# A fused attention and feed-forward kernel on eight cores: its first part is rearranged, and one load near its end moves with it

## The chip, the cores and the metric

The kernel runs on the 8 cores of one Trainium2 chip. Each core has a matrix engine (PE, TensorE), a vector engine (DVE), an activation engine (ACT), GpSimd (POOL) and a sync engine (SP) that only issues transfers; 16 DMA engines per core move the data. The cores work on separate tokens and never talk to each other. The time is that of the slowest core, in microseconds (us); lower is better.

## The reference

The input is x of 4 x 4096 tokens with 2048 values each. In short:

```
xn = layernorm(x)                                   # per token, no weights
qkv = per 64-wide channel c: xn[c] @ Wqkv[c] + b    # 32 channels, 64x192 each
attn = softmax over channels of q . k / 8, per token and per feature d
s = (attn applied to v) @ Wout + bout
g = silu( silu(xn @ w_gate * s_gate) * (xn @ w_up * s_up) @ w_down * s_down )
out = x + s * g                                     # w_*: int8, 2048 x 8192 and back
```

The scores have one entry per pair of channels and per feature (32 x 32 x 64 per token), so the attention is elementwise work for DVE (products, maxima, sums) and ACT (exponentials), not matrix work. The feed-forward part is matrix work.

## The kernel before, in words

A core has 2048 tokens: 16 parts of 128 tokens (`ti` 0 to 15) in 4 tiles of 512 (`tt`). x of a part is loaded in full precision (1 MB), DVE computes its statistics (`stats`, four `bn_stats` of 0.6 us and two small steps), ACT normalizes it (`norm`) into a bf16 buffer of 128 x 2048, PE transposes it in four steps of four small matmuls, and each step's result is evicted from PSUM into `xn`. The parts of tile 0 come first (`transpose`, `evict_t`). The other 48 transposing steps (`transpose7`, `evict_t7`, steps v of 16 to 63) share one PSUM bank, `pb[7]`: a step waits for the eviction of the one ahead of it, on ACT.

PE's program is a written-out list of 6144 **steps**. In the first 4096 steps PE does 256 units of the gate and up products (`gate_up`, 16 steps of two 512-column matmuls each; L1001 and L1003), in the rest 256 blocks of the down product (`down`, 8 steps of two matmuls, L1037). The step number S orders the work of every engine: each engine's loop runs over S, or over groups with a step of their own, and puts its other work where tables say. Nothing is timed; where an engine reaches a piece whose input is missing, it waits, and all that stands behind it waits too.

- Tile 0's q, k, v: 48 chunks x (`Q_STEP`, from step 4, 1.25 per step). PE multiplies a chunk into one of four banks, ACT evicts the even ones and DVE the odd ones into four rooms of `fin` (`stage`), and after every fourth chunk SP writes the room to DRAM (`spill`, twelve for tile 0, four of which also go to `qkv`). Room f%4 is free for spill f's chunks when spill f-4 has landed (`d_st`).
- The attention runs in 256 groups t of 8 per 64 tokens. Group t stands at step `base(t)`, which starts at `G0` and grows by `PITCH`. On DVE: `multiply` (L817, q times k), `subtract` (L826), then for the group before it three halvings (`halve_first`, L834), and `weigh` (L874) for the one three before. On ACT: `exp_group` (L650) at base+12, `recip` at base+50. On PE: `sums` at base+48 (L1051) and `project` later (L1071).
- `ln_step(ti)` says at which step part ti of tiles 1 to 3 has its statistics and transposes.
- From step 4096 each of the 16 groups `gr` of blocks gives four output pieces n. ACT evicts them (`evict_down`), DVE multiplies by s and adds x (`final`, L750 and L753), SP writes them (`store_y`). s of group gr is loaded from DRAM by `load_sfin(gr)` (L463; `fin<-s_d`) into one of two rooms. In the same stretch SP brings the fused activations of the next tile back into `xn` in quarters of 2 MB (`load_fuse`, L454; `xn<-fuse_d`), for the blocks b0 = 51, 55, 59 and 63 of each 64.

SP's order is what its loop says:

```
if jg == 3 and b0 % 4 == 3 and tt < 3:
    load_fuse(tt + 1, q)
gr = b0 // 16
if b0 % 16 == 12 and gr < 12:
    ...
    load_sfin(gr)
```

Of the kernel before, what the change touches and what calls it, by code (L numbers as in the profile page):

```python
# [6 lines left out]
F32 = mybir.dt.float32  # L7
# [7 lines left out]
CH = 16  # L15
# [84 lines left out]
G0 = 60  # L100
PITCH = [(0, 22.3), (560, 21.9), (2448, 22.7), (4096, 23.4)]
# [59 lines left out]
L_0 = 44  # L161
TR_0 = 32
TR_D = 7
L_D = 29


def ln_step(ti):
    k = ti - 4
    return L_0 + L_D * k if k < 4 else STEPS * NBH + 12 + 40 * (k - 4)

# [27 lines left out]
TR_T = table(LAST, lambda v: ln_step(v // 4) + TR_0 + TR_D * (v % 4), range(16, 64))  # L198
TRE_T = table(LAST, lambda v: ln_step(v // 4) + TR_0 + 2 + TR_D * (v % 4), range(16, 64))
# [9 lines left out]
def build_program():  # L209
# [19 lines left out]
    with ExitStack() as ctx:  # L229
# [39 lines left out]
        e_f32 = E_b[:].bitcast(F32)  # L269
        fin_bf = fin[:].bitcast(BF16)  # L270
# [6 lines left out]
        def x_room(ti):  # L277
            if ti < 4:
                return e_f32[:, ti * 2048:(ti + 1) * 2048]
            return fin[:, 2048:4096] if ti % 2 == 0 else e_f32[:, 5 * 2048:6 * 2048]  # L280

# [21 lines left out]
        d_x = [sem(f"d_x{i}") for i in range(6)]  # L303
# [68 lines left out]
        def sync_engine(e):  # L372
            def load_x(ti):
                if ti == 4:
                    e.wait_ge(d_st[2], st_count(2, 11))
                    e.wait_ge(d_st[3], st_count(3, 11))
                if ti >= 6:
                    e.wait_ge(a_ln, 4 * (ti - 1))
                r = ti if ti < 4 else 4 + ti % 2
                e.dma_start(out=x_room(ti), in_=x_tm[ti * 128:(ti + 1) * 128, :]).then_inc(d_x[r], 16)  # L380
# [106 lines left out]
            for ti in range(4):  # L487
                load_x(ti)
            for f in range(12):
                spill(f)  # L490
                if f == 3:
                    load_k_first()
            load_v_first()
            load_x(4)
            load_x(5)
            n_sub = n_v = 2
            for S in range(NSLOT * STEPS + 64):
                u, c = S // STEPS, S % STEPS
                for ti in LN_T[S]:
                    if ti + 2 < 16:  # L500
# [18 lines left out]
                if u >= NU and c in (0, 8):  # L519
# [5 lines left out]
                    if b0 % 16 == 12 and gr < 12:  # L525
# [175 lines left out]
        def vector_engine(e):  # L701
            e.memset(eps_c[:], float(EPS)).then_inc(v_const, 1)

            def stats(ti):
                b = ti % 2
                e.wait_ge(d_x[ti if ti < 4 else 4 + ti % 2], 16 * (1 if ti < 4 else (ti - 4) // 2 + 1))
                if ti >= 2:
                    e.wait_ge(a_ln, 4 * (ti - 1))
                for c in range(4):
                    e.bn_stats(bst[:, b * 24 + c * 6:b * 24 + c * 6 + 6],  # L710
                               x_room(ti)[:, c * 512:(c + 1) * 512]).then_inc(v_bn, 1)
                e.bn_aggr(mv[:, 2 * b:2 * b + 2],
                          bst[:, b * 24:(b + 1) * 24])._wait_ge(v_bn, 6 * ti + 4).then_inc(v_bn, 1)
                e.tensor_scalar_mul(nmean[:, b:b + 1], mv[:, 2 * b:2 * b + 1],
                                    -1.0)._wait_ge(v_bn, 6 * ti + 5).then_inc(v_bn, 1)
# [176 lines left out]
            while n_q < N_X and Q_STEP[n_q] < G0 - 4:  # L892
                evict_q(n_q)
                n_q += 2
            q_max(0, 0)
            n_fuse = n_fin = 0
            n_ln = 4
            n_l3 = n_max = 0
            for t in range(NG + 4):
# [10 lines left out]
                if t < NG:  # L910
                    while n_q < N_X and Q_STEP[n_q] <= S + 2:
                        evict_q(n_q)
                        n_q += 2
                    subtract(t)
                    while n_q < N_X and Q_STEP[n_q] <= S + 6:
                        evict_q(n_q)
                        n_q += 2
# [38 lines left out]
        def tensor_engine(e):  # L956
# [40 lines left out]
            def gate_up(u, c):  # L997
                tt = UNITS[u][1]
                w = (wgu_of(u) % 2) * 4096
                rv = xn[:, tt * 8192 + c * TT:tt * 8192 + (c + 1) * TT]  # L1000
                e.matmul(pb[2 * (u % 2)][:, 0:TT], wring[:, w + c * 128:w + (c + 1) * 128], rv,  # L1001
                         start=(c == 0), stop=(c == CH - 1))
                o = e.matmul(pb[2 * (u % 2) + 1][:, 0:TT], wring[:, w + (CH + c) * 128:w + (CH + c + 1) * 128], rv,  # L1003
                             start=(c == 0), stop=(c == CH - 1))
                if c == CH - 1:
# [206 lines left out]
```

## Time and profile before

| what | us |
|---|---|
| median of 3 runs | 3010.47 |
| the three runs | 3008.93, 3010.47, 3119.94 |
| the profiled execution | 3014.74 |
| its span on the slowest core, number 2 | 3013.2 |
| spans of the eight cores | 2988.5 to 3013.2 |

The span is from the first to the last instruction of the slowest core; the execution took 1.5 us more. All times below are us from the start of that span, on core 2 unless another is named. A row of the timeline gives start, duration, engine, source line, operation, output<-input, shapes, the count, and in brackets how long the engine stood idle before and what ended that.

### The profile page before, as it was taken

What the parts mean: (1) busy time and instruction counts of PE and PEld (TensorE: products, weight loads), DVE (VectorE), ACT (ScalarE), POOL (GpSimd) and SP (SyncE); (2) the same over time, 40 slices, a digit from 0 to 9 for tenths busy, and PEclk for the clock granted to TensorE, in tenths of its full rate; (3) what the DMA queues carried; (4) which work ended last, traced back from release to release, by engine and by line L of the source; (5) the groups of instructions that cost most, each with busy time, mean ns of one, the idle gap of its engine ahead of it and who ended that gap; (6) DMA issues with size and microseconds to landing.
All of it is one profiled execution on the core that took longest, in us unless ns stands there. A gap on an engine that the chain in (4) does not pass through costs nothing.

```text
span 3013.2 us, 40873 instructions; the slowest of 8 cores (2988.5 to 3013.2 us)
## 1 busy us (share of the span) xinstructions
PE 2908.7 (97%) x14496; PEld 1315.8 (44%) x14496; DVE 2665.3 (88%) x2594; ACT 2145.1 (71%) x2127; POOL 474.8 (16%) x680
## 2 busy tenths in 40 slices
PE   5799899999999999999999999999999998998999
PEld 2344344444444444444444444444444443443444
DVE  4799889999999999999999999999998997997922
ACT  5789788898899889888788888874444544554411
POOL 0010011111111111111111111112221221221210
PEclk9999999999999999999999999999999999999999
DMA  8666467777766677666666665579899899989675
GB/s 238 218 181 182 123 164 196 180 187 174 173 171 165 155 169 175 162 150 148 147 139 154 140 155 144 136 239 274 247 271 306 246 271 302 258 235 320 194 222 200
DMA packets 242439, 595.77 MB, mean 198 GB/s; under 512 B 19648, under 2 KB 111808, under 8 KB 226752
## 3 DMA queue, kind: packets, MB, share of 16 engines
q0 software_dynamic: 97056, 400.09, 52.0%
q1 hardware_dynamic: 144464, 192.97, 20.6%
q8 instruction: 120, 1.97, 0.3%
q14 instruction: 79, 0.65, 0.1%
q10 hardware_dynamic: 720, 0.10, 0.0%
HBM read 225.05 MB, written 83.89 MB: 103 GB/s over the span
## 4 chain that ended last, share of the span: by engine, by line
PE 80%; DMA 8%; ACT 6%; DVE 4%; issue 3%; SPq 1%; DVEq 0%; ACTq 0%; POOLq 0%
PE pb L1001 26%; PE pb L1003 26%; PE pb L1037 22%; DMA fin<-s_d 3%; PE pb L1071 3%; DMA y_fm<-fin 2%; ACT E_b L650 2%; PE pb L1051 2%; PE pb L994 1%; DVE E_b L826 1%; DVE E_b L817 1%; DMA fuse_d<-gs 1%; DVE z L834 0%; DMA wring<-wgu_pk 0%; ACT us L615 0%
## 5 line engine op out<-in xcount | busy, mean ns | idle before, releaser
L1001 PE MATMUL pb<-xn,wring 128*128 128x512 bf16 x4096 | 1564.2, 382 | 3.5 <-ACT us L615 1.4
L1003 PE MATMUL pb<-xn,wring 128*128 128x512 bf16 x4096 | 1563.1, 382 | 0.0
L650 ACT ACTIVATE E_b<-E_b 128x4096 bf16<-128x4096 bf16 x256 | 924.0, 3609 | 45.3 <-DVE E_b L826 44.6
L1001 PEld LDWEIGHTS pb<-xn,wring 128*128 128x128 bf16 x4096 | 401.3, 98 | 497.2 <-issue 56.8
L1003 PEld LDWEIGHTS pb<-xn,wring 128*128 128x128 bf16 x4096 | 402.3, 98 | 449.3 <-issue 8.5
L817 DVE TENSOR_TENSOR E_b<-qkv 128x4096 bf16<-128x4096 bf16 x256 | 585.1, 2285 | 11.1 <-PE pb L1071 10.8
L874 DVE TENSOR_TENSOR E_b<-E_b,u_b 128x4096 bf16<-128x4096 bf16 x256 | 585.1, 2286 | 0.1
L826 DVE TENSOR_TENSOR E_b<-E_b,smax 128x4096 bf16<-128x4096 bf16 x256 | 585.1, 2285 | 0.1
L1037 PE MATMUL pb<-xn,wring 128*128 128x512 bf16 x2320 | 521.8, 382 | 0.0
L1037 PE MATMUL pb<-xn,wqkv_b 128*128 128x512 bf16 x1776 | 398.2, 380 | 1.6 <-ACT us L615 1.6
L834 DVE TENSOR_TENSOR z<-E_b 128x2048 bf16<-128x2048 bf16 x256 | 312.4, 1220 | 83.5 <-ACT E_b L650 83.5
L1142 POOL DMA_DIRECT2D E_b<-E_b x256 | 227.7, 890 | 878.2 <-DVE E_b L874 828.4
L1037 PEld LDWEIGHTS pb<-xn,wring 128*128 128x128 bf16 x2320 | 224.1, 98 | 270.9 <-issue 14.8
L642 ACT ACTIVATE lnz<-pb 128x128 f32<-128x128 f32 x256 | 71.0, 277 | 343.2 <-PE pb L1051 341.9
L613 ACT ACTIVATE gs<-pb,sg_c 128x512 bf16<-128x512 f32 x256 | 174.2, 681 | 166.6 <-PE pb L1003 120.2
L1037 PEld LDWEIGHTS pb<-xn,wqkv_b 128*128 128x128 bf16 x1776 | 171.1, 98 | 207.8 <-issue 10.7
L843 DVE TENSOR_TENSOR z<-z 128x1024 bf16<-128x1024 bf16 x256 | 175.5, 686 | 0.3 <-DVE z L834 0.3
L615 ACT ACTIVATE us<-pb,su_c 128x512 bf16<-128x512 f32 x256 | 174.3, 681 | 0.0
L620 ACT ACT_TABLE_LOAD x128 | 164.2, 1283 | 2.4
L1136 POOL DMA_DIRECT2D wring<-wd_pk x145 | 79.5, 548 | 420.2 <-PE pb L1037 380.3
L1125 POOL DMA_DIRECT2D wring<-wgu_pk x86 | 48.0, 558 | 614.2 <-PE pb L1003 598.1
L620 ACT ACTIVATE gs<-gs 128x1024 bf16<-128x1024 bf16 x128 | 135.3, 1057 | 1.4
(68 smaller groups left out, 1743.8 us busy)
## 6 DMA issues: line engine op xcount, KB each, us to landing
E_b<-E_b POOLq DMA_DIRECT2D x328, 512.0 KB, 5.8
wring<-wgu_pk POOLq DMA_DIRECT2D x88, 1024.0 KB, 5.6
wring<-wd_pk POOLq DMA_DIRECT2D x145, 512.0 KB, 5.3
wqkv_b<-wd_pk POOLq DMA_DIRECT2D x111, 512.0 KB, 5.8
fuse_d<-gs SPq DMA_DIRECT2D x128, 256.0 KB, 5.0
xn<-fuse_d SPq DMA_DIRECT2D x16, 2048.0 KB, 14.4
qkv<-qkv_d SPq DMA_DIRECT2D x124, 256.0 KB, 6.8
qkv_d<-fin SPq DMA_DIRECT2D x48, 512.0 KB, 5.6
```

Source lines behind the costliest of these rows:

```text
L615: e.activation(us[:, o:o + TT], pb[2 * (u % 2) + 1][:, 0:TT], AF.Identity, scale=su_c[:, m:m + 1]).then_inc(a_cp, 1)
L620: e.activation(pair, pair, AF.Silu)._wait_ge(a_cp, 4 * (k + 1)).then_inc(a_silu, 1)
L650: e.activation(ev, ev, AF.Exp)._wait_ge(v_msub, t + 1).then_inc(a_exp, 1)
L817: e.tensor_tensor(ev, q4, k4, ALU.mult).then_inc(v_S, 1)
L826: e.tensor_tensor(ev, ev, m4, ALU.subtract)._wait_ge(v_S, t + 1).then_inc(v_msub, 1)
L834: e.tensor_tensor(l1, ev[:, :, 0:1024], ev[:, :, 1024:2048], ALU.add)._wait_ge(a_exp, t + 1).then_inc(v_l1, 1)
L843: o = e.tensor_tensor(l2, l1[:, :, 0:512], l1[:, :, 512:1024], ALU.add)
L874: e.tensor_tensor(ev, ev, u4, ALU.mult)._wait_ge(v_u, t + 1).then_inc(v_uE, 1)
L1001: e.matmul(pb[2 * (u % 2)][:, 0:TT], wring[:, w + c * 128:w + (c + 1) * 128], rv, start=(c == 0), stop=(c == CH - 1))
L1003: o = e.matmul(pb[2 * (u % 2) + 1][:, 0:TT], wring[:, w + (CH + c) * 128:w + (CH + c + 1) * 128], rv, start=(c == 0), stop=(c == CH - 1))
L1037: o = e.matmul(pb[jj][:, 0:TT], w[:, mi * 128:(mi + 1) * 128], xn[:, q * 8192 + mi * TT:q * 8192 + (mi + 1) * TT], start=(q == 0 and mi == ...
L1142: e.dma_start(out=E_b[:, b:b + 2048], in_=E_b[:, b + 2048:b + 4096], accum_op=ALU.add).then_inc(d_acc[ROOM[t]], 16)
```

## The change

Nine things change, all of them places or sizes:

1. x of parts 4 to 7 is loaded at once behind parts 0 to 3, into rooms of `xn` that later tiles fill, each with a semaphore of its own. Part 4's load waits on SP until the first gate/up weights have landed (`d_w0`), part 5's until Wqkv has (`d_wqkv`). Parts 8 and 9 take the places where 4 and 5 were loaded.
2. x of part 0 comes in two halves, and the first two `bn_stats` need the first half only.
3. `load_k_first` (k for the first two sets of 64 tokens) stands behind the eighth spill, not the fourth.
4. PE does the first unit for the first two parts' 256 tokens behind the third part's transposes, then transposes part 3, then does the other 256 columns.
5. DVE takes part 4's statistics ahead of all its chunk evictions and spreads part 5's over them; all 24 evictions now stand ahead of `k_high`.
6. `G0` 60 becomes 50, and `PITCH` changes: 23.5 (was 22.3) up to step 540, then 21.9, then 22.6 and 23.3 (were 22.7 and 23.4). Group 0 stands 10 steps earlier, group 8 at the same step, groups 25 to 64 15 steps later, group 255 one step later.
7. `ln_step`: parts 4 to 7 at 32, 64, 96, 128 (were 44, 73, 102, 131), parts 8 to 15 from 168 every 43 (was from 204 every 40).
8. The four transposing steps of a part stand 8 steps apart (parts 4 to 7) or 10 (parts 8 to 15); they stood 7 apart.
9. `load_sfin(gr)` moves from block 16 gr + 12 to block 16 gr + 2.

The diff, cut to what is spoken of:

```diff
-G0 = 60
-PITCH = [(0, 22.3), (560, 21.9), (2448, 22.7), (4096, 23.4)]
+G0 = 50
+PITCH = [(0, 23.5), (540, 21.9), (2448, 22.6), (4096, 23.3)]
...
-    return L_0 + L_D * k if k < 4 else STEPS * NBH + 12 + 40 * (k - 4)
+    return L_0 + L_D * k if k < 4 else L_0 + 4 * L_D + 8 + 43 * (k - 4)
+
+def tr_step(v):
+    return ln_step(v // 4) + TR_0 + (8 if v < 32 else 10) * (v % 4)
...
         def x_room(ti):
             if ti < 4:
                 return e_f32[:, ti * 2048:(ti + 1) * 2048]
+            if ti < 8:
+                return xn_f32[:, ti * 2048:(ti + 1) * 2048]
...
             def load_x(ti):
                 if ti == 4:
+                    e.wait_ge(d_w[0], 16)
+                if ti == 5:
+                    e.wait_ge(d_wqkv, 16)
+                if ti == 8:
                     e.wait_ge(d_st[2], st_count(2, 11))
                     e.wait_ge(d_st[3], st_count(3, 11))
...
-            for ti in range(4):
+            for ti in range(8):
                 load_x(ti)
             for f in range(12):
                 spill(f)
-                if f == 3:
+                if f == 7:
                     load_k_first()
             load_v_first()
-            load_x(4)
-            load_x(5)
+            load_x(8)
+            load_x(9)
...
-                    if b0 % 16 == 12 and gr < 12:
+                    if b0 % 16 == 2 and gr < 12:
...
             evict_t(2)
             evict_t(3)
-            n_q = 1
-            while n_q < N_X and Q_STEP[n_q] < G0 - 16:
-                evict_q(n_q)
-                n_q += 2
+            stats(4)
+            for i in range(N_X // 2):
+                evict_q(2 * i + 1)
+                if i % 3 == 2 and i < 18:
+                    stats_part(5, i // 3)
             k_high(0, 0)
             k_low(0, 0)
...
-            for ti in range(4):
+            for ti in range(3):
                 transpose(ti)
+            e.wait_ge(d_w[0], 16)
+            e.wait_ge(a_xt, 4)
+            e.wait_ge(v_xt, 4)
+            for c in range(CH):
+                gate_up(0, c, 0, 256)
+            transpose(3)
```

Three places in the order. First SP's queue near step 4500, at the end of the first tile of the down product; `y_fm<-fin` and `fin<-x_fm` are an output piece and the next x piece, `qkv<-qkv_d` the next tokens' q, k and v. Before:

```order
L401 DMA qkv<-qkv_d 64x2x1024 x2
L421 DMA qkv<-qkv_d 128x1024
L454 DMA xn<-fuse_d 128x8192 x2
L463 DMA fin<-s_d 128x8x256
L426 DMA qkv<-qkv_d 128x1024
L454 DMA xn<-fuse_d 128x8192
```

and with the change, the same stretch from the load of s on:

```order
L481 DMA fin<-s_d 128x8x256
L502 DMA y_fm<-fin 128x512
L490 DMA fin<-x_fm 128x512
L472 DMA xn<-fuse_d 128x8192
L502 DMA y_fm<-fin 128x512
L490 DMA fin<-x_fm 128x512
L502 DMA y_fm<-fin 128x512
L490 DMA fin<-x_fm 128x512
L419 DMA qkv<-qkv_d 64x2x1024 x2
L439 DMA qkv<-qkv_d 128x1024
L472 DMA xn<-fuse_d 128x8192 x3
```

The load of s stood behind three of the four 2 MB quarters and now stands ahead of all four.

Second, SP's first transfers. Before:

```order
L380 DMA E_b<-x_tm 128x2048 x4
L391 DMA qkv_d<-fin 128x8x256 [waits a_q,v_q] x4
L401 DMA qkv<-qkv_d 64x2x1024 [waits d_st0,d_st1,d_st2,d_st3]
L401 DMA qkv<-qkv_d 64x2x1024 x3
L391 DMA qkv_d<-fin 128x8x256 [waits a_q,v_q]
L395 DMA qkv<-fin 128x2x256
```

and with the change:

```order
L395 DMA E_b<-x_tm 128x1024
L396 DMA E_b<-x_tm 128x1024
L398 DMA E_b<-x_tm 128x2048 x3
L398 DMA xn<-x_tm 128x2048 [waits d_w0]
L398 DMA xn<-x_tm 128x2048 [waits d_wqkv]
L398 DMA xn<-x_tm 128x2048 x2
L409 DMA qkv_d<-fin 128x8x256 [waits a_q,v_q] x5
L413 DMA qkv<-fin 128x2x256
```

Four loads of x now stand ahead of the first spill, and the fifth spill no longer waits for the first four to land.

Third, ACT around the first exponential (`E_b<-E_b`); `gs<-pb` and `us<-pb` evict a unit, `gs<-gs` is its silu, `xn<-pb` a transposing step's eviction. Before:

```order
L568 ACTIVATE fin<-fin,nb,rstd 128x2048 [waits p_t,d_st0,d_st1,a_ln]
L613 ACTIVATE gs<-pb,sg_c 128x512 [waits p_ffn]
L615 ACTIVATE us<-pb,su_c 128x512
L620 ACTIVATE gs<-gs 128x1024 [waits a_cp]
L650 ACTIVATE E_b<-E_b 128x4096 [waits v_msub]
L594 ACTIVATE xn<-pb 128x4x128 [waits p_7]
```

and with the change:

```order
L586 ACTIVATE fin<-xn,nb,rstd 128x2048 [waits p_t,d_st0,d_st1,a_ln]
L631 ACTIVATE gs<-pb,sg_c 128x512 [waits p_ffn]
L633 ACTIVATE us<-pb,su_c 128x512
L668 ACTIVATE E_b<-E_b 128x4096 [waits v_msub]
L631 ACTIVATE gs<-pb,sg_c 128x512 [waits p_ffn]
L633 ACTIVATE us<-pb,su_c 128x512
L638 ACTIVATE gs<-gs 128x1024 [waits a_cp]
L612 ACTIVATE xn<-pb 128x4x128 [waits p_7] x2
```

Between the first exponential and the eviction of the first late transposing step there now stand a unit's eviction and a silu.

## Rows read from the trace of the kernel before

**Rows 1.** Head of the profile's page

```profile
span 3013.2 us, 40873 instructions; the slowest of 8 cores (2988.5 to 3013.2 us)
```

**Rows 2.** Waits of PE, whole span: line waited for, us in total, times, longest

```profile
PE pb L1051 <- DVE z L854: 31.9, 3, 14.4
PE pb L977 <- ACT xn L594: 25.1, 14, 4.7
...
PE pb L986 <- ACT fin L586: 6.9, 2, 5.8
PE pb L977 <- ACT fin L568: 6.5, 1, 6.5
```

**Rows 3.** The same view on core 3, the shortest

```profile
PE pb L1051 <- DVE z L854: 16.5, 2, 13.5
```

**Rows 4.** Chain of work that ended last, in order of time: start, us, what

```profile
2230.19 10.36 PE pb L1037 x48
...
2251.24 35.33 DMA fin<-s_d
2291.12 12.72 PE pb L1037 x48
...
2532.56 3.27 PE pb L1037 x10
...
2787.19 4.39 PE pb L1037 x12
```

**Rows 5.** Timeline of DVE, 2215 to 2310

```profile
2286.66 0.42 DVE L750 TENSOR_TENSOR us<-us,fin 128x512 bf16<-128x512 bf16 x1 [10.69 <-DMA fin<-s_d]
```

**Rows 6.** Timeline of SP's queue, same stretch

```profile
2249.93 1.12 SPq L454 DMA_DIRECT2D xn<-fuse_d  x2
2251.24 0.37 SPq L463 DMA_DIRECT2D fin<-s_d  x1
```

**Rows 7.** DMA issues, same stretch: count, KB each, median us to landing

```profile
xn<-fuse_d SPq DMA_DIRECT2D x4, 2048.0 KB, 19.8
...
fin<-s_d SPq DMA_DIRECT2D x1, 512.0 KB, 35.3
```

**Rows 8.** Timeline of PE, four places of the first 105 us

```profile
30.73 0.58 PE L1001 MATMUL pb<-xn,wring 128*128 128x512 bf16 x1 [0.88 <-DVE xn L720]
...
61.37 0.58 PE L986 MATMUL pb<-xn,wqkv_b 128*128 128x512 bf16 x1 [5.81 <-ACT fin L586]
...
93.62 0.59 PE L977 MATMUL pb<-ident,fin 128*128 128x128 bf16 x4 [6.52 <-ACT fin L568]
...
102.55 0.58 PE L977 MATMUL pb<-ident,fin 128*128 128x128 bf16 x4 [3.59 <-ACT xn L594]
```

**Rows 9.** Timeline of SP's queue, 38 to 55

```profile
38.30 7.26 SPq L391 DMA_DIRECT2D qkv_d<-fin  x4
51.34 2.61 SPq L401 DMA_DIRECT2D qkv<-qkv_d  x4
```

**Rows 10.** Time to landing of x (L380) before 80 us

```profile
DMA to landing us min/median/max: 7.5/12.1/17.8
```

**Rows 11.** The same of the first four spills (L391)

```profile
DMA to landing us min/median/max: 3.1/4.0/6.1
```

**Rows 12.** The same of Wqkv (L1119), issued at 16.24

```profile
DMA to landing us min/median/max: 13.9/13.9/13.9
```

**Rows 13.** Timeline, first multiplication (DVE), first exponential (ACT)

```profile
90.38 2.29 DVE L817 TENSOR_TENSOR E_b<-qkv 128x4096 bf16<-128x4096 bf16 x1
...
98.30 3.62 ACT L650 ACTIVATE E_b<-E_b 128x4096 bf16<-128x4096 bf16 x1
```

**Rows 14.** Busy time by stretch: PE, PEld, DVE, ACT, POOL, then PE's clock

```profile
90.38:340.00 249.62, 225.16 (x1186) 101.85 (x1187) 230.06 (x247) 222.99 (x251) 24.18 (x34) 0.95 0.60 176
340.00:2200.00 1860.00, 1850.53 (x9209) 836.01 (x9207) 1771.10 (x1659) 1535.40 (x1531) 281.31 (x367) 1.00 0.69 173
60.00:67.00 7.00, 5.63 (x14) 2.00 (x15) 2.91 (x4) 4.37 (x6) 0.00 (x0) 0.51 1.10 360
```

More of the change, by code:

```diff
@@ L197 @@
 LN_T = table(LAST, lambda ti: ln_step(ti) + 14, range(4, 16))
-TR_T = table(LAST, lambda v: ln_step(v // 4) + TR_0 + TR_D * (v % 4), range(16, 64))
-TRE_T = table(LAST, lambda v: ln_step(v // 4) + TR_0 + 2 + TR_D * (v % 4), range(16, 64))
+TR_T = table(LAST, tr_step, range(16, 64))
+TRE_T = table(LAST, lambda v: tr_step(v) + 2, range(16, 64))
 Q_0 = 4
@@ L302, in build_program @@
         d_wout = sem("d_wout")
-        d_x = [sem(f"d_x{i}") for i in range(6)]
+        d_x = [sem(f"d_x{i}") for i in range(10)]
+        d_xh = sem("d_xh")
         d_w = [sem(f"d_w{i}") for i in range(2)]
@@ L702, in vector_engine, with stats_part, stats @@
             e.memset(eps_c[:], float(EPS)).then_inc(v_const, 1)
-            def stats(ti):
+            def stats_part(ti, c):
                 b = ti % 2
[L706 to L709, printed above, removed]
+                if c == 0:
+                    signal, count = x_landed(ti)
+                    e.wait_ge(signal, count)
+                    if ti >= 2:
+                        e.wait_ge(a_ln, 4 * (ti - 1))
+                if c == 2 and ti == 0:
+                    e.wait_ge(d_xh, 16)
+                if c < 4:
                     e.bn_stats(bst[:, b * 24 + c * 6:b * 24 + c * 6 + 6],
                                x_room(ti)[:, c * 512:(c + 1) * 512]).then_inc(v_bn, 1)
[L712 to L715, printed above, removed]
+                elif c == 4:
+                    e.bn_aggr(mv[:, 2 * b:2 * b + 2],
+                              bst[:, b * 24:(b + 1) * 24])._wait_ge(v_bn, 6 * ti + 4).then_inc(v_bn, 1)
+                else:
+                    e.tensor_scalar_mul(nmean[:, b:b + 1], mv[:, 2 * b:2 * b + 1],
+                                        -1.0)._wait_ge(v_bn, 6 * ti + 5).then_inc(v_bn, 1)
+            def stats(ti):
+                for c in range(6):
+                    stats_part(ti, c)
             def evict_t(ti):
@@ L885, in vector_engine @@
             evict_t(3)
-            n_q = 1
-            while n_q < N_X and Q_STEP[n_q] < G0 - 16:
-                evict_q(n_q)
-                n_q += 2
+            stats(4)
[3 more added lines that the diff above has]
+                    stats_part(5, i // 3)
             k_high(0, 0)
             k_low(0, 0)
-            while n_q < N_X and Q_STEP[n_q] < G0 - 4:
-                evict_q(n_q)
-                n_q += 2
             q_max(0, 0)
             n_fuse = n_fin = 0
-            n_ln = 4
+            n_ln = 6
             n_l3 = n_max = 0
@@ L1010, in unit_start @@
                 k = wgu_of(u)
-                if u == 0 or wgu_of(u - 1) != k:
+                if u and wgu_of(u - 1) != k:
                     e.wait_ge(d_w[k % 2], 16 * (k // 2 + 1))
```

41 lines of the change are left out of this document (22 added, 19 removed).

## The prediction

> **What bounds the kernel now.** I read the page's head first: 3013.2 us on the slowest core, 24.7 less on the fastest [rows 1]. From 340 to 2200 us PE is busy 1850.5 of 1860 us at full clock, so there is nothing there for an order of work to give back [rows 14]. So I ask PE's waits where the rest goes [rows 2]. Four lines hold 70.4 us: three waits of the sums for DVE (31.9), fourteen of transposing steps for ACT's evictions (25.1), and two single places early on (6.9 and 6.5). The chain in order of time then gives the place of the first line: near 2251, 2497 and 2753 a load of s is on it, and PE stands still behind it [rows 4]. The timelines of the first 105 us give the places of the others [rows 8].
>
> A wait costs more than itself, since PE starts again at the lower of its two clocks: 48 matmuls behind the wait near 2290 took 12.72 us where 48 take 10.36 undisturbed, and 60 to 67 us shows a mean granted clock of 0.51 with PE busy 5.63 us, of which half, 2.8, is lost [rows 4, 14]. I price such an episode at 2.0 to 2.8 us.
>
> **The load of s near the end.** The load for the fourth, eighth and twelfth group of blocks is issued just behind two 2 MB quarters of activations, issued at 2249.93, and takes 35.33 us where the quarters take 19.8 in the median [rows 4, 6, 7]. DVE's piece that needs it stands idle 10.69 us [rows 5]; behind that piece stand the third halving, so the sums, so PE. Moved ten blocks ahead, it is issued 10 x 16 x 0.216 = 34.5 us of PE time earlier (10.36 / 48 = 0.216 a matmul), ahead of all four quarters. It has 15 blocks, 51.8 us, until its group's pieces are due, against the 35.3 that it took in the worst place. The room it writes was read a group earlier, so the move adds no wait on SP; behind it there stand the writes of output pieces, which would be held if it did. What it takes out on core 2: 31.9 us of waits, and for the clock (12.72 - 10.36) + (3.27 - 10 x 0.216) + (4.39 - 12 x 0.216) = 2.4 + 1.1 + 1.8, and 0.37 at each of the three sums, since four of their matmuls take 0.59: 6.4. **Together 38.3.** What is late next there is the quarters themselves, which PE did not wait for, and the next k, which DVE did not. If those hide half of one wait the term is 31; more than 38.3 it cannot be. On core 3 the line is 16.5 in place of 31.9, so it gains less, but it is 24.7 us ahead [rows 1, 3]: after this move the cores lie close together, and core 2 or one near it still ends last.
>
> **x of parts 4 to 7 early.** The wait of 6.52 us at 93.62 is for part 4, whose x was asked for last in the front. It goes, with 2.0 of clock: **-8.5** [rows 8]. Against it: four loads of 1 MB now stand on SP's queue ahead of the spills. Among the first four loads each takes (17.8 - 7.5) / 3 = 3.4 us, from the shortest to the longest of their landings [rows 10]. Part 5's load waits for Wqkv, which landed at 16.24 + 13.9 = 30.1 [rows 12] and now shares the engines with part 4's: 33.5. Three loads behind it end at 43.8 to 45. The first spill, issued near 38 [rows 9], took 3.1 to 6.1 us [rows 11]; it now lands at 46 to 48. Chunk 16 needs its room, and PE reaches chunk 20, which needs chunk 16's bank, at about 44.8. So a wait of 0 to 4, with 0 to 2.4 of clock: I take 5.5, **+5.5**, since transfers of one queue landed in their order of issue everywhere that I looked (the s load behind the quarters is the plainest case [rows 6, 7]).
>
> By the Trainium skill (DMA: Bandwidth & Descriptors, Queues, rings and completion order) descriptors of a ring are consumed in order, which agrees with those rows, but completion is "not FIFO per issuing engine". Were a spill able to overtake the x loads, this term would be nothing and the sum 5.5 lower.
>
> **k behind the eighth spill.** SP stood at the k loads until the fourth spill had landed and issued them from 51.34 on for 2.61 us, with the fifth spill behind them, whose room PE then waited for: 6.9 us in two waits, and 2.8 of clock [rows 2, 9, 14]. **-9.7.** It costs DVE nothing: k was on the chip long before the chunk evictions ahead of `k_high` ended. Now the eighth spill is ahead of k and k may be what DVE waits for; that moves the first multiplication by 0 to 3 us and is in the next term.
>
> **First unit in halves, statistics on DVE.** The first 256 columns take 32 x 0.108 = 3.5 us at full clock, twice that at the lower, and fill time in which PE stood before part 3's transposes; but part 3's transposes now end later, and DVE does part 4's statistics (four of 0.6 and 0.4, 2.9 us) ahead of its first chunk eviction. Gain 2 to 4, loss 1 to 3 : **-1** (bounds -4 to +1). The halved first load saves 1.2 us on part 0 only, and part 1's chain stays.
>
> **Attention sooner.** The first multiplication stood at 90.38; with k at 63 to 67 and 6.3 us of bounds it can start at 70 to 73, some 17 us sooner. But that is not PE's gain. The first exponential, 3.62 us, now stands on ACT ahead of a unit's eviction, a silu and the eviction of step 16, while PE is at step 72 already: a wait of about 7.5 where it was 3.59 [rows 8, 13]. **+4** (0 to +7). DVE's lead of 17 us is partly idle again: the sums of group 0 come at step 98, 48 steps behind its place, whenever DVE is done.
>
> **Wider places.** Of the 25.1 us of eviction waits 21.5 in 13 pieces remain, with about 8 of clock: 29.5. DVE is busy 230.06 of 249.62 us there, so it can give back 19.6 at most if its work stays, and 2.9 more for part 5's statistics, now done before [rows 14]. ACT is busy 222.99. Without the statistics of 11 parts DVE's 230.06 are (230.06 - 11 x 2.9) / 21 = 9.4 us a group: with 2.9 per part that is 0.52 us a step for parts 5 to 7 (9.4 / 22.3 + 2.9 / 29) and 0.49 behind them, against 0.48 for PE (two matmuls of 0.216 and some 0.05 for transposes and sums). With the change it is 0.49 and 0.47, about what PE needs. With an exponential of 3.6 us, transposing steps 7 apart (3.0 us of PE) can't outlast one; 10 apart (4.3 us) they can. I take **-12** (bounds -4 to -21).
>
> **Later.** Groups 25 to 64 start 15 steps later and regain 14 of them by the end at 22.6 and 23.3, 0.043 us a group tighter; DVE is busy 1771.1 of 1860 us, so this hides: 0 (bound +6) [rows 14].
>
> **The sum.** Front: -8.5 + 5.5 - 9.7 - 1 + 4 - 12 = -21.7. End: -38.3. Together -60.0 on an execution of 3014.74: 2954.7. The median of the three runs is 4.3 below that execution, and part of that are waits of the kind that go, so I take a little under half of it off: **2953**, 1.9% faster.
>
> **The rivals.**
> A, the forecast, front -15 to -27 and the end in full: 2947 to 2962. Chance 0.52.
> B, the front gives nearly all: DVE is the bound from 90 to 340, starts 17 us sooner, and its idle time closes too; the ordering waits of ACT stay small. Then -32 to -38 in front: 2938 to 2947, take 2943. For it: DVE's 92% busy. Against: the new place of the first exponential, and the sums of group 0, which PE reaches only 48 steps behind. Chance 0.25.
> C, the front gives next to nothing: spills behind the x loads and waits for exponentials eat what the two single places gave, -4 to -14: 2962 to 2972, take 2967. For it: ACT's order [rows 13]. Chance 0.15.
> D, the change does not do what it says at the end: the piece of DVE finds another input late, the next k or the quarter, since the same bytes go through in the same stretch. Half of 38.3 stays: 2972 to 2985. Against it: no wait of PE for a quarter in rows 2. Chance 0.05.
> E, slower: DVE cannot hold the narrower pitch from step 540 on. It starts 15 steps late and has some 10.3 us of PE time a group, of which its 95% are 9.8 [rows 14]; where it needs more than the pitch, every group adds the excess to the end. From 10.3 + 0.26 us a group, over 231 groups, the 60 are gone; at 0.35 over, the time is 2953 + 81 = 3034. It would take 8% more DVE time a group than the rows show. Chance 0.03.
>
> **How the numbers follow.** About 2% is what a measurement of this kernel can tell from no change: 2950.3 is that line. B lies under it and a quarter to a third of A: 0.25 + 0.15 = 0.40 faster, 0.58 within, 0.02 slower. The range takes in A, most of B and C: 2939 to 2971.
>
> **What would show it.** At the end: no DVE wait for s in the three places, the loads landing in under 20 us, and PE's line of waits for the sums gone. In front: a wait of PE for chunk evictions near 45 us with the first spill landing at 46 or later; step 48's work done 5 to 6 us sooner; the first multiplication at 70 to 73; a wait of 6 to 9 us at the second late transposing step; the sum of such waits down from 25.1 to about 17. I am wrong if the spill lands by 43, if that second step waits under 4, or if PE waits for DVE between 340 and 2200.

## The result

The kernel before took 3011.14 us (median) and the changed kernel 0.9952 of that, 95% interval [0.9938, 0.9967]: 14.5 us less, where 57.5 to 60 were forecast. In three of its six executions the cores of one die ran at a lower clock, which lifts its plain median to 3054.95; times and stretches are compared, here and below, from executions or cores without that. The profiled execution took 2996.37.

The head of the profile after answers to [rows 1]. The slowest core gained 18.4 us, and the fastest 12.8.

```profile
span 2994.8 us, 40939 instructions; the slowest of 8 cores (2975.7 to 2994.8 us)
```

These are the waits of PE over the whole span of core 5, the slowest after. They answer to [rows 2]; each row has the line that waited, what ended the wait, us in total, times, longest.

```profile
PE pb L1014 <- ACT fin L621: 23.1, 13, 2.6
PE pb L997 <- ACT xn L612: 17.4, 10, 5.6
...
PE pb L1091 <- DMA E_b<-E_b: 6.1, 4, 4.4
...
PE pb L1006 <- ACT fin L604: 5.3, 3, 2.8
PE pb L1021 <- DMA wring<-wgu_pk: 3.7, 2, 3.4
PE pb L1006 <- DVE fin L764: 3.1, 1, 3.1
```

The line that headed [rows 2], 31.9 us of sums waiting for DVE, is gone. The transposing steps (L997, before L977) went from 25.1 to 17.4. But a new line heads the list. L1014 is `qkv_chunk7`, the q, k and v chunks of tiles 1 to 3, and it waits 13 times for ScalarE (ACT) to empty the one bank that chunks and transposes share (L621, `evict_q7`). The kernel before has 1.5 us of it, in two waits.

To see where time is won and lost I cut every core's span at two marks: the second half (`us<-pb`) of the eviction of the unit that ends at step 544, and of the one that ends at step 4096. They are called the front, the middle and the end. The table has the median over the eight cores, with their range, in us.

| kernel | to step 544 | 544 to 4096 | from 4096 to the end |
|---|---|---|---|
| before | 361.3 (356.6 to 363.5) | 1659.8 (1659.2 to 1660.8) | 982.6 (970.6 to 989.2) |
| after | 336.4 (332.3 to 338.6) | 1693.5 (1689.3 to 1699.8) | 958.7 (952.1 to 963.1) |
| after less before | -24.9 | **+33.7** | -23.9 |

The three sum to -15.1, close to the -14.5 timed. The front gave what was forecast (21.7) and a little more. The end gave less than the 38.3. The middle, which I had put at 0, took back 33.7, on all eight cores. The windows that answer to [rows 14] agree: columns are us and busy time of PE, PEld, DVE, ACT, POOL, then PE's clock.

```profile
90.38:340.00 249.62, 237.84 (x1286) 109.58 (x1284) 222.92 (x242) 226.05 (x257) 26.18 (x37) 0.98 0.60 171
340.00:2200.00 1860.00, 1831.08 (x9057) 825.34 (x9056) 1749.69 (x1635) 1517.85 (x1507) 277.24 (x361) 0.99 0.68 170
```

In the front PE is 12.7 us busier than it was and DVE 7.1 less busy. From 340 on PE is 19.5 us less busy, and so is every other engine: none of them is the one that works more.

Next, what stands at such a wait. This is the timeline of ACT on core 5, followed by two rows of PE's; each row has the start, the duration and, in brackets, the idle time before and what ended it.

```profile
385.48 0.69 ACT L631 ACTIVATE gs<-pb,sg_c 128x512 bf16<-128x512 f32 x1 [1.11 <-PE pb L1023]
386.06 0.68 ACT L633 ACTIVATE us<-pb,su_c 128x512 bf16<-128x512 f32 x1
386.76 1.28 ACT L638 ACT_TABLE_LOAD   x1
388.05 1.06 ACT L638 ACTIVATE gs<-gs 128x1024 bf16<-128x1024 bf16 x1
389.13 1.28 ACT L668 ACT_TABLE_LOAD   x1
390.42 3.62 ACT L668 ACTIVATE E_b<-E_b 128x4096 bf16<-128x4096 bf16 x1
393.95 0.67 ACT L621 ACTIVATE fin<-pb,bias_c 128x512 bf16<-128x512 f32 x1
```

```profile
386.14 0.38 PE L1014 MATMUL pb<-xn,wqkv_b 128*128 128x512 bf16 x1
...
394.76 0.59 PE L1014 MATMUL pb<-xn,wqkv_b 128*128 128x512 bf16 x1 [2.63 <-ACT fin L621]
```

The chunk's matmul is issued at 386.14. ACT has the silu with a table load on either side of it and then an exponential ahead of the chunk's eviction, so the bank is empty only at 394.6. The next chunk stands 13 steps behind the first, 13 x 2 x 0.216 = 5.6 us of PE. PE waits. The same chunk (53) in the kernel before, on core 2, has the same instructions around it in another order (ACT, then PE):

```profile
408.82 1.28 ACT L620 ACT_TABLE_LOAD   x1
410.12 1.06 ACT L620 ACTIVATE gs<-gs 128x1024 bf16<-128x1024 bf16 x1
411.08 0.67 ACT L603 ACTIVATE fin<-pb,bias_c 128x512 bf16<-128x512 f32 x1
411.77 1.28 ACT L642 ACT_TABLE_LOAD   x1
...
413.59 3.60 ACT L650 ACTIVATE E_b<-E_b 128x4096 bf16<-128x4096 bf16 x1
```

```profile
408.86 0.38 PE L994 MATMUL pb<-xn,wqkv_b 128*128 128x512 bf16 x1
414.91 0.38 PE L994 MATMUL pb<-xn,wqkv_b 128*128 128x512 bf16 x1
```

Here the chunk is evicted between silu and exponential, 2.2 us behind its matmul, and PE's next chunk comes 6.05 us later without a wait.

Why does this come back 13 times? Three rhythms run beside each other, in steps: a chunk every 13, a silu every 32, an exponential every 21.9. Five chunks are 65 steps, two silus 64, three exponentials 65.7. So once the three stand badly to each other, they do so every 65 steps for a while, drift apart, and come back. The tables of the program say how often. I count a chunk when a silu falls between 4 steps before and 2 steps behind its matmul, and an exponential between 1 before and 2 behind. The kernel before has none of its 144 chunks so placed; the changed one has 12 (chunks 48, 53, 58, then 80, 85, 90, 112, 117 and so on). The waits of the trace are at these places: on core 5, 12 of the 13 are those of the chunk right behind each of the 12 (49, 54, 59, 81 and so on), and the thirteenth is 0.24 us. The groups of attention stand 15 steps later from step 540 on, because their distance in front went from 22.3 to 23.5 steps. That was meant for the front alone.

### The profile page after: what moved, and what is told of

Its sections match the earlier page's. It is cut to its first block, busy times and chain, and to the rows that moved or that the text cites. A ratio compares the mean times of both kernels' runs of the same rounds, so it can differ in the third digit from the quotient of the medians.

```text
span 2994.8 us, 40939 instructions; the slowest of 8 cores (2975.7 to 2994.8 us)
## 1 busy us (share of the span) xinstructions
PE 2905.7 (97%) x14528; PEld 1319.1 (44%) x14528; DVE 2665.4 (89%) x2594; ACT 2146.5 (72%) x2127; POOL 475.1 (16%) x680
## 4 chain that ended last, share of the span: by engine, by line
PE 83%; ACT 6%; DMA 5%; issue 3%; DVE 2%; SPq 0%; DVEq 0%; POOL 0%; ACTq 0%; POOLq 0%
PE pb L1057 26%; PE pb L1021 26%; PE pb L1023 26%; PE pb L1091 3%; ACT E_b L668 2%; PE pb L1071 2%; DMA E_b<-E_b 2%; PE pb L1014 1%; DMA wring<-wgu_pk 1%; ACT L638 1%; DMA wqkv_b<-wd_pk 1%; DMA qkv_d<-fin 1%; ACT gs L638 1%; DVE E_b L854 1%; ACT gs L631 1%
## 5 line engine op out<-in xcount | busy, mean ns | idle before, releaser
L1021 PE MATMUL pb<-xn,wring 128*128 128x512 bf16 (+1 forms) x4112 | 1564.2, 381 | 6.7 <-DMA wring<-wgu_pk 3.7
L1023 PE MATMUL pb<-xn,wring 128*128 128x512 bf16 (+1 forms) x4112 | 1563.0, 380 | 0.0
L1021 PEld LDWEIGHTS pb<-xn,wring 128*128 128x128 bf16 x4112 | 404.1, 98 | 496.5 <-issue 57.5
L1057 PE MATMUL pb<-xn,wring 128*128 128x512 bf16 x2320 | 519.5, 380 | 0.0
```

The lines of the kernel that those rows point to most:

```text
L1021: e.matmul(pb[2 * (u % 2)][:, n0:n1], wring[:, w + c * 128:w + (c + 1) * 128], rv, start=(c == 0), stop=(c == CH - 1))
L1023: o = e.matmul(pb[2 * (u % 2) + 1][:, n0:n1], wring[:, w + (CH + c) * 128:w + (CH + c + 1) * 128], rv, start=(c == 0), stop=(c == CH - 1))
L1057: o = e.matmul(pb[jj][:, 0:TT], w[:, mi * 128:(mi + 1) * 128], xn[:, q * 8192 + mi * TT:q * 8192 + (mi + 1) * TT], start=(q == 0 and mi == ...
```

## The experiments

**Theory 1**: this coincidence on ACT. **Theory 2**: transfers that the new front has moved. **Theory 3**: DVE, which can't hold the narrower distance of the groups (the rival E of the prediction). Unless it says otherwise, a kernel is the changed one with one edit, and computes the same. Ratios are to the kernel before on the same chip, with their 95% interval.

### The chunks moved (chunks8, chunks2, before_chunks6)

```diff
-    return STEPS * Q_SLOT + 13 * (X - N_X)
+    return STEPS * Q_SLOT + 8 + 13 * (X - N_X)
```

> The changed kernel, with every q, k and v chunk of tiles 1 to 3 eight steps later (step 584 + 13 per chunk in place of 576 + 13), nothing else. Theory 1 (coincidence on ScalarE): in the changed kernel 12 chunks find both a silu with its two table loads and an exponential ahead of their eviction on ScalarE, and TensorE's next chunk waits; eight steps later the order has none. Then TensorE's waits for the eviction of a chunk fall from 23 us to under 3, the stretch between steps 544 and 4096 costs about 5 rather than 35 us against the kernel before, and the time is 2962 to 2972. Theory 2 (contention of the weight loads and spills with something the front moved): the chunks' place does not matter much, 2990 to 3000. Theory 3 (the narrower pitch of the groups, which VectorE can't hold): 2990 to 3000, with waits for VectorE in the middle.

0.9876 [0.986, 0.9891], 37 us below the kernel before. The middle took 1672.5 in place of 1693.5, and the line of chunk waits is nearly gone (core 3, from 340 to 2060 us):

```profile
PE pb L1014 <- ACT fin L621: 4.3, 2, 3.4
PE pb L1021 <- DMA wring<-wgu_pk: 3.3, 5, 1.0
PE pb L1091 <- DMA E_b<-E_b: 2.7, 3, 1.7
```

So 21 of the 33.7 us went with eight steps. Theories 2 and 3 expected nothing. But 12.7 stayed: one chunk wait of 3.4 us that my count does not have (on core 2 with an episode at the lower clock beside it), and waits for weights. Ahead of that chunk's eviction ACT had stood idle for a store of activations; this is the row of ACT on core 3:

```profile
1132.64 0.69 ACT L631 ACTIVATE gs<-pb,sg_c 128x512 bf16<-128x512 f32 x1 [4.16 <-DMA fuse_d<-gs]
```

The time was 7 us above the upper end of what theory 1 expected.

> The changed kernel, with every chunk of tiles 1 to 3 two steps later, nothing else. Theory 1: by the order, 26 chunks in place of 12 now have both a silu and an exponential ahead of their eviction, so the waits of TensorE for the eviction of a chunk go from 23 to 45 to 55 us and the time to 3015 to 3030. Theories 2 (contention of transfers) and 3 (VectorE late): 2990 to 3000, as two steps move neither transfers nor VectorE's load.

The same edit with `+ 2`. 0.9943 [0.9922, 0.9965], no worse than the changed kernel. Theory 1 missed with its size: 26 coincidences by the count, but 22.2 us of waits in 20 pieces on core 1, 19 of them right behind a counted chunk; seven counted chunks made none.

```profile
PE pb L1014 <- ACT fin L621: 22.2, 20, 2.4
```

A wait is as long as ACT's rest of work when PE arrives, and two steps of later arrival take about 0.9 us off each. The count tells whether, not how much. The clock adds to this: PE's idle time in the middle was 26.8 us on this core, with no episode at the lower clock; in the changed kernel it is 27.3 on core 5, and four such episodes (granted clock 0.5) cost 9.0 more.

> The kernel before, with every chunk of tiles 1 to 3 six steps later, nothing else of the change. Theory 1: the order goes from no such coincidence to 27, at about 2 us each that is 50 to 60 us, so 3050 to 3075, and the waits of TensorE for a chunk's eviction, which the kernel before does not have, appear. Theory 2 (something that the new front does to transfers) and theory 3 (narrower pitch): neither is in this kernel, 3005 to 3020.

The kernel before with `+ 6`: 1.0111 [1.0089, 1.0133], 33 us slower, less than the 50 to 60 of theory 1 and far from the nothing of the others. The middle took 1692.7, and its waits are there though the kernel has no part of the change:

```profile
PE pb L994 <- ACT fin L603: 28.5, 23, 2.2
```

### The groups of attention put back, and moved alone (after_att, before_att)

```diff
-G0 = 50
-PITCH = [(0, 23.5), (540, 21.9), (2448, 22.6), (4096, 23.3)]
+G0 = 60
+PITCH = [(0, 22.3), (560, 21.9), (2448, 22.7), (4096, 23.4)]
```

> The changed kernel with one part undone: the first place and the distances of the attention groups as in the kernel before (group 0 at 60, then 22.3, 21.9 from step 560, 22.7, 23.4), so that chunks and exponentials stand to each other as they did. Chunks stay where the change has them. Theory 1 (the middle is lost where a chunk's eviction has a silu and an exponential ahead of it on ScalarE): the stretch from step 544 to 4096 takes 1661 us as in the kernel before and not 1695; the front loses 0 to 5 of its 25; the whole is 2955 to 2968. Theory 2 (something that the earlier loads or the wider parts left behind lengthens the middle): the stretch stays above 1680 and the time above 2980.

0.9842 [0.9821, 0.9863], 47.6 us below the kernel before. One part of the change undone is worth 33 us. The middle took 1663.3, the front 345.2 (8.8 us more than the changed kernel), the end 951.0. The chunk waits from 340 to 2060 on core 7:

```profile
PE pb L1014 <- ACT fin L621: 3.3, 4, 2.1
PE pb L1021 <- DMA wring<-wgu_pk: 2.4, 3, 1.8
```

Theory 2 is out: the early loads, the place of k and the wider places are all still in this kernel.

> The kernel before with this part of the change alone: group 0 at 50, then 23.5, 21.9 from step 540, 22.6, 23.3. Theory 1: the 12 coincidences come with it, the stretch from step 544 to 4096 takes 1690 to 1697 us in place of 1660 and TensorE waits 20 us for evictions of chunks there; the front moves by less than 8 either way; the whole is 3035 to 3050. Theory 2: the stretch stays at 1660 to 1665 and the whole at 3005 to 3020.

The kernel before with the opposite edit: 1.0161 [1.0135, 1.0186], 48 us slower and above the 3035 to 3050 expected. The middle took 1691.7, with the changed kernel's line to within 0.2 us:

```profile
PE pb L994 <- ACT fin L603: 23.3, 13, 2.6
```

The rest of the 48 is in the end, 998.4 in place of 982.6: the old waits of the sums for DVE came to 41.1 us there on core 5, where core 2 of the kernel before has 31.9. That I had not expected. The front gained 1.9, against the 8.8 that the same edit is worth in the changed kernel.

### The silu moved (silu8)

```diff
-                if c == 2 and 2 <= u <= NU and u % 2 == 0:
+                if c == 8 and 2 <= u <= NU and u % 2 == 0:
                     silu(u // 2 - 1)
```

> The changed kernel, with the silu of each pair of units issued at step 8 of the second unit's successor in place of step 2, six steps later in ScalarE's order, and nothing else. Chunks and exponentials stay where the change has them: 26 chunks still have an exponential just ahead of their eviction, but none has the silu with its two table loads there too. If it takes both (theory 1), the stretch from 544 to 4096 falls from 1695 to 1661 to 1670 us and the whole to 2965 to 2975. If the exponential alone does it (theory 1b), the waits stay: 1685 to 1697 in the stretch and 2988 to 3000. If the later silu delays VectorE's products and the stores behind them, new waits stand there.

0.9863 [0.9845, 0.9881]. The middle took 1666.2. Of the chunk waits 0.2 us is left on core 0:

```profile
PE pb L1021 <- ACT gs L631: 3.2, 1, 3.2
PE pb L1057 <- ACT us L633: 1.6, 1, 1.6
...
PE pb L1014 <- ACT fin L621: 0.2, 1, 0.2
```

The chunk and the exponential stand as in the changed kernel, as ACT's timeline shows (core 0), and the silu comes behind the chunk's eviction:

```profile
376.86 3.62 ACT L668 ACTIVATE E_b<-E_b 128x4096 bf16<-128x4096 bf16 x1
380.36 0.69 ACT L621 ACTIVATE fin<-pb,bias_c 128x512 bf16<-128x512 f32 x1
381.07 1.28 ACT L638 ACT_TABLE_LOAD   x1
```

So it takes both: an exponential of 3.6 us alone leaves the eviction in time. It also gave something that no theory had in it. The front ended at 328.6, 7.8 us sooner than in the changed kernel, with transposing steps waiting 10.2 us on core 3.

### Other distances in front (att_229, att_step, att_step2)

> The changed kernel, with the groups of the front 22.9 steps apart in place of 23.5 and nothing else. The first group stays at step 50. By the order the 12 places where a chunk's eviction has a silu and an exponential ahead of it become none, since every group behind step 540 stands 13 steps sooner. If the coincidence is the cause, the stretch from step 544 to 4096 takes 1661 to 1668 us; the front keeps 16 to 25 us, since the exponentials there meet other transposing steps: 2957 to 2966 in all. If it isn't, 2990 and more.

`PITCH = [(0, 22.9), ...]` gave 0.9896 [0.9873, 0.9919], but on a chip whose granted clock was 0.81 for parts of the last third. On cores 0 to 3 the middle took 1661.8 to 1666.2, and step 544 came at 338.3 to 341, 339.5 in the median. The coincidence left; of the front about 3 us were given up.

```diff
-PITCH = [(0, 23.5), (540, 21.9), (2448, 22.6), (4096, 23.3)]
+PITCH = [(0, 23.5), (490, 26.5), (540, 21.9), (2448, 22.6), (4096, 23.3)]
```

> The changed kernel, with three groups 26.5 steps apart between steps 490 and 540, so that the front keeps its distance of 23.5 and every group behind it stands 6 steps later. By the order the coincidences go from 12 to none. The front should keep its 25 us, the stretch from step 544 to 4096 should take 1661 to 1668 us, the whole 2955 to 2962, if the phase of the exponentials to the chunks decides. If a later place of all groups is what costs (VectorE and the end of attention late), this kernel is slower than the changed one: 2997 or more.

This moves every group behind the front another 6 steps **later**. The middle took 1659.2, as in the kernel before (core 1):

```profile
PE pb L1057 <- ACT us L633: 1.6, 1, 1.6
PE pb L1021 <- DMA wring<-wgu_pk: 1.5, 1, 1.5
PE pb L1091 <- DMA E_b<-E_b: 0.7, 1, 0.7
```

The front ended at 337.6. Theory 3 is out: the groups are later still at the same distances behind step 540, and nothing waits for DVE. It took 2986.54 where the kernel before took 3027 to 3036, one execution only, above the 2955 to 2962 expected; 20 to 39 us of its end went to a granted clock of 0.81.

> The kernel of att_step once more, on another chip, since the chip of the first comparison ran its last third at a lower clock. If the phase of exponentials to chunks is the whole cause of the miss, front 25, middle 0 and end 28 to 34 add up: 53 to 59 below the kernel before, ratio 0.980 to 0.983. If something else of the later places costs, the ratio is 0.988 or more.

On this chip cores 0 to 3 ended late in every execution, the kernel before included, at mean granted clocks of 0.965 and less. On cores 4 to 7 the last one ended at a median of 2967 against 3009.6: 0.986, a gain of 42, short of the 53 to 59 of its expectation. These cores too lost 11 to 13 us from step 4096 on, in pieces of 15 us at a granted clock of 0.81; what the kernel before lost there on this chip has no trace. Front (338.3) and middle (1660.9) are as expected; the sum with the end was not shown here.

### The parts of the front (after_k3, after_narrow, whole_unit)

```diff
-                if f == 7:
+                if f == 3:
                     load_k_first()
```

> The changed kernel with k asked for behind the fourth spill again, as before, and not behind the eighth. It prices that part of the front, forecast at 9.7 us. With it undone SP stands at the k loads with the fifth spill behind them: step 544 comes 7 to 11 us later and the whole is 3001 to 3007. If k's place is worth nothing here, since the spills now land later behind the loads of x (10 us each in place of 3 to 6): 2993 to 2999.

0.9976 [0.9964, 0.9988]. Step 544 came at 344.4, 8.0 us later. Forecast for this part: 9.7.

```diff
-L_D = 32
+L_D = 29
-    ... L_0 + 4 * L_D + 8 + 43 * (k - 4)
+    ... L_0 + 4 * L_D + 8 + 40 * (k - 4)
-    ... (8 if v < 32 else 10) * (v % 4)
+    ... 7 * (v % 4)
```

> The changed kernel with the parts as close as before (29 and 40 steps in place of 32 and 43, transposing steps 7 apart in place of 8 and 10), the first one still at step 32. It prices the wider places, forecast at 12 us (bounds 4 to 21). If so, step 544 comes 4 to 21 us later, with waits of transposing steps for ScalarE back from 17 to some 25 us, and the whole at 3000 to 3015. If ScalarE and VectorE, not the places, set that pace: within 3 us of the changed kernel, 2993 to 3000.

0.9983 [0.9971, 0.9994]. Step 544 came at 345.4, 9.0 us later, and the waits of transposing steps are at 23.9 on core 7 (17.4 in the changed kernel). Forecast: 12, bounds 4 to 21.

> The changed kernel, with the first unit's matmuls of 512 columns again behind the transposes of all four parts, as before; VectorE's statistics of parts 4 and 5 and all else stay. It prices the halved unit, forecast at 1 us with bounds of a gain of 4 and a loss of 1. If the fill time was empty, undoing it costs 2 to 4 us: 2996 to 3001. If not, 2993 to 2997.

The transposes of all four parts come first and the first unit's matmuls have 512 columns. Step 544 came at 337.5, 1.1 us later; forecast 1. The timed ratio, 0.9984 [0.9971, 0.9996], is from the chip of att_229, where the end took 964 to 994, and says nothing of the front.

### The end (before_sfin2)

```diff
-                    if b0 % 16 == 12 and gr < 12:
+                    if b0 % 16 == 2 and gr < 12:
```

> The kernel before, with only the load of s for a group of down blocks asked for ten blocks earlier (at block 2 of 16 rather than 12). It prices the end part alone. If the forecast term of 38.3 holds: 2973. If the gain is what the trace of the changed kernel shows over the down part (28): 2982 to 2984. If the gain there came from the front having moved everything: 3005 to 3015.

The kernel before with this line alone: 0.9887 [0.9871, 0.9902], 34 us faster. Front and middle did not move (361.4, 1660.7); the end went from 982.6 to 952.4. So 34 of the 38.3 are there when the load moves alone. Core 2 ends last here as before. Its end is 30.7 us shorter: PE's idle time went from 33.4 to 5.7 us, and what the lower clock cost from 6.0 to 2.9. A wait of 3.2 us for one of the 2 MB quarters is new:

```profile
PE pb L1037 <- DMA xn<-fuse_d: 3.2, 1, 3.2
```

In the changed kernel the end took 958.7, with an idle time of 7.7 us on the slowest core.

### The two together (step_silu, step_near, best, best_near)

step_silu is att_step with the first 17 silus at step 8:

```diff
-                if c == 2 and 2 <= u <= NU and u % 2 == 0:
+                if c == (8 if u <= 34 else 2) and 2 <= u <= NU and u % 2 == 0:
```

> The kernel of att_step with the first 17 silus (pairs of units up to unit 34, ahead of the first chunk of tile 1) at step 8 in place of step 2. silu8's front stood 9 us ahead of the changed kernel's at step 544, with 10 us in place of 17 of transposing steps waiting for ScalarE. If that came from the silus, this kernel's step 544 comes 6 to 10 us sooner than in att_step2 and the whole is lower by that. If it came from something behind, no difference.

Step 544 came at 329.1, 9.2 us sooner than in att_step2, and the middle took 1660.1. Of cores 4 to 7 the last ended at a median of 2957.8 against 2967. The front's gain of silu8 is that of the early silus.

> The kernel of att_step with the projections near the start of each tile's down blocks at 132 steps in place of 124 behind their group, 8 steps later, nothing else. In the changed kernel the projection waits 3 to 10 us there, near 2290 and 2535, for the halves that DMA adds while four 2 MB quarters land. If that is what the end kept of the forecast 38, the waits for DMA of halves in the down part go to under 1 us, and the down part is 4 to 8 us shorter on the cores that had them. If the later projection holds a room that VectorE needs, its lines of waits for the sums grow instead, and the time is longer.

Inconclusive. The waits that it was to remove were gone already in att_step2: on cores 4 to 7 neither kernel has a wait of the projection (L1091) behind 2000 us, and PE's idle time from step 4096 on was 1.6 to 5.0 us and is 1.7 to 3.6 here.

> The kernel of step_silu once more, on another chip: the changed kernel with three groups 26.5 steps apart between steps 490 and 540 and the first 17 silus at step 8 in place of step 2. If the leads of the traces add up, front 33, middle 0, end 28 to 34: 61 to 67 below the kernel before, ratio 0.978 to 0.980. If only the cores of one die showed them, or other cores end last: 0.983 or more.

The kernel of step_silu again, on a chip whose cores 4 to 7 had mean granted clocks of 0.96 to 0.98 in the kernel before and here. On cores 0 to 3 the last one ended at a median of 2959.3 over five executions (2951.6 to 2964.1), and 3014.2 in the kernel before (3012.4 to 3014.4, four executions): 55 us, a ratio of 0.982, against an expected 61 to 67. Front 328.8, middle 1659.2; a granted clock of 0.81, 45 to 48 us long in all, cost these cores 8 to 9 us behind step 4096. A ratio with an interval is not to be had from it.

> The kernel of best, with the projections near the start of each tile's down blocks at 132 steps in place of 124 behind their group. If the projection's waits for halves added by DMA still cost there, it is 2 to 5 us faster than best on the slowest core; if the move of all groups by 6 steps has already taken them away, within 1.5 us of best.

Last core at a median of 2957.6, 1.7 us from best. Projections 8 steps later are worth nothing that shows.

## Why the prediction was wrong

**The step that failed** is the one headed "Later": groups 25 to 64 start 15 steps later, "so this hides: 0 (bound +6)". The runs showed +33.7 in its place. I asked there whether DVE could hold the new distances, and DVE could: its waits for the exponential went up, from 53.8 to 62.7 us in the stretch 340 to 2060, so it was not the late one. I did not ask what 15 steps do to the order on ACT. The chances were wrong with it: no rival had this mechanism, and E, the slower one, was about DVE. I read "PE is busy 1850.5 of 1860 us" [rows 14] as a sign that nothing there could change. It says that nothing there can be gained. The signs that I had named for being wrong were about the spill, the second late transposing step and DVE; the first and the last did not come, the second came on core 0 alone (3.83 us, where the mark was 4), and for ACT between 340 and 2200 I had named none.

**The front**, -21.7 forecast and -24.9 measured, comes close in part by luck. Three of its terms are about right, and the one for attention has the wrong sign:

- k behind the eighth spill: 9.7 forecast, 8.0 by after_k3.
- Wider places: 12 forecast, 9.0 by after_narrow.
- The halved unit with the statistics: 1 forecast, 1.1 by whole_unit. The loss in it, chunks waiting for DVE, is in the list of waits after: 3.1 us once, at 39.07.
- Attention sooner: +4 forecast. Put back together with its distances it costs 8.8 us (after_att), so these two are a gain. About 3 of it is the distance of 23.5 against 22.9 (att_229). The first multiplication came at 77.62 on core 5 and at 73.1 to 77.6 on the eight cores, where 70 to 73 was said. The wait behind the first exponential, at the second late transposing step, is 5.61 us at 90.04 and 3.8 to 6.1 on the eight cores: less than the 7.5 and, but for one core, the 6 to 9 that I named.
- x of parts 4 to 7, -3 in sum: not measured alone. The four parts above come to some 27 us when each is undone by itself, 2 more than the front gained, so by difference this term gave nothing; but parts undone one by one need not add up. The wait of 6.52 us is gone. Against it stood a wait for the first spill, forecast at 5.5 with its clock. It is 2.79 us, and no episode at the lower clock follows:

```profile
50.62 0.38 PE L1006 MATMUL pb<-xn,wqkv_b 128*128 128x512 bf16 x1 [2.79 <-ACT fin L604]
```

The spill was issued at 39.66 and took 10.0 us, to 49.70, where the first four had taken 3.1 to 6.1 [rows 11]; on the eight cores it landed at 46.2 to 49.7, and 46 to 48 was forecast. The last x load ahead of it took 13.5, to 47.50. The first row is the spill's, the second holds the last two x loads, and each is the time from issue to landing, in us:

```profile
DMA to landing us min/median/max: 10.0/10.0/10.0
```

```profile
DMA to landing us min/median/max: 10.9/12.2/13.5
```

So the spill did not pass the x loads that were issued 5.7 and 6.2 us ahead of it. By the Trainium skill (DMA: Bandwidth & Descriptors, Queues, rings and completion order) completion is "not FIFO per issuing engine"; the transfers of this queue did land in their order here, and that is one place.

**The end**, 38.3 forecast: it was mis-sized. The mechanism holds. The load is issued at 2234.96 where it was 2251.24 [rows 6], takes 6.0 us where it took 35.3 [rows 7], and the sums wait for DVE no longer, but for 0.2 us once. What it gave is 34 timed when moved alone, and 30.7 by the trace on core 2, for which I had added it up: 27.7 of idle time in place of the 31.9, and 3.1 of clock in place of the 6.4. I had ruled out that PE would wait for a quarter, and it does, for 3.2 us there and for 3.8 on core 3 of the changed kernel. On the changed kernel the end gave 28.6 from slowest core to slowest core, 23.9 in the median. What is short there is a new wait, of the projection for halves that a DMA adds while four 2 MB quarters land. PE's timeline on core 5 has it:

```profile
2293.66 1.06 PE L1091 MATMUL pb<-E_b,wout_b 128*64 128x512 bf16 x4 [4.38 <-DMA E_b<-E_b]
```

The adds issued from 2270.8 to 2288.8 took 19.8 to 22.7 us to land; from 2000 to 2200 they took 5.3 to 9.9.

```profile
DMA to landing us min/median/max: 19.8/21.2/22.7
```

With the groups where they were (after_att) the end took 951.0, with 0.4 us of this wait on core 7, so it comes from the new places of the groups. It is not that they are late: with all of them 6 steps later still (att_step2) cores 4 to 7 have none of it. How it depends on their place was not tried apart.

What stays open: why chunks8 kept 12.7 us in the middle. Its traces have 8.4 more of PE's idle time there than the kernel before in the median of the cores (11.8 and 3.4) and 1.7 to 3.4 for the clock, but what made the store and the weights late was not tried. Open too is the timed ratio of the best version on a chip without stretches at 0.81.

## What to carry to other kernels

When a change shifts one periodic stream of work against others, check the order on every engine that serves them, stage by stage, far behind the place of the edit: here 15 steps meant for the first tenth cost 34 us in the middle, and 6 more took them away. A stretch in which the critical engine is fully busy has nothing to give, but can lose; a list of which items stand ahead of a shared bank's eviction, counted from the program's own tables before and after, would have shown 0 against 12. Such a count tells that waits come, and their size has to be worked out from how much work is left when the waiting engine arrives.

## What the runs showed of the hardware

- ACT loads a table ahead of each silu and another ahead of the next exponential or logarithm, 1.28 us each. A silu of 1.06 us so occupies ACT for 3.6, as long as an exponential over 4096 columns (3.62).
- The same idle time cost less clock in more and shorter pieces. In the middle of chunks2 the chunk waits were 20 or 21 of 1.1 us in the mean, and the eight cores lost 0 to 3.4 us at a granted clock of 0.5 (1.2 GHz). In the changed kernel they were 12 to 14 of 1.7 to 1.9 us, and the cores lost 3.4 to 11.6. PE's idle time was 26.5 to 41.0 us and 26.3 to 38.9.
- In the last three sets of runs the cores had stretches behind step 4096 at a granted clock of 0.81, neither 0.5 nor 1, in which PE waited for little: 1.6 to 8.0 us idle, and 3 to 105 us lost to the clock. In att_229 two cores were at it from 1907 us to the end and lost 215. The columns are those of the windows above, for core 6:

```profile
2000.00:3100.00 1100.00, 1098.45 (x4544) 457.25 (x4543) 789.40 (x764) 438.83 (x366) 201.29 (x322) 0.81 0.76 228
```

  The kernel before shows mean granted clocks of 0.96 to 0.98 on the cores that lost most, and 0.989 to 0.992 in its first profile.
